# Sums of squares of both value heads in the even slot, output projection one slot later, taps of two convolutions alternated

## What was changed

The squares of both heads get a buffer each, and TensorE takes both heads' sums in the even slot after them, with one scaling on ScalarE and one root on GpSimd for the pair. The output projection moves from slot s+1 to slot s+2, and the adding on VectorE from s+2 to s+3. The split of the output weights moves one slot later on ScalarE and VectorE. VectorE's three taps for v and three for q or k, which stood one convolution after the other, alternate, and the low part of the output weights, which stood between them, stands after both. The diff, cut:

```diff
...
@@ -106,7 +106,7 @@
         psA, psB, psT, psO, psR, psS = (bank(n) for n in ("psA", "psB", "psT", "psO", "psR", "psS"))
         psW = bank("psW", 2)
         psRv = psR[:, 0:QC * RW].rearrange("p (q c) -> p q c", c=RW)
-        ps_sums = psR[:, QC * RW:QC * RW + QC]
+        ps_sums = psR[:, QC * RW:QC * RW + NV * QC].rearrange("p (v q) -> p v q", v=NV)
         psQ = psS
         yT = psO[:, :]
         psWv = psW[:, :].rearrange("p (q o) -> p q o", o=HID)
@@ -571,9 +571,10 @@
                 subtract_decays(kk)
                 mask_decays(kk)
 
-            def rstd_of(u, par):
-                pool.wait_ge(ms_ready, u + 1)
-                pool.tensor_tensor(rstd[:, par, :], ms[:, par, :], half[:, 0:QC], ALU.pow).then_inc(rstd_ready, 1)
+            def rstd_of(p):
+                pool.wait_ge(ms_ready, p + 1)
+                pool.tensor_tensor(rstd[:, p % 2, :, :].rearrange("p v q -> p (v q)"), ms[:, :, :].rearrange("p v q -> p (v q)"),
+                                   half[:, 0:NV * QC], ALU.pow).then_inc(rstd_ready, 1)
 
 
             first_parts = solve_parts(0, 1)
@@ -602,8 +603,8 @@
                 else:
                     splits_ = list(splits)
                 for j in range(NU):
-                    if not (first and j == 0):
-                        rstd_of(i * NU + (j - 1), (j - 1) % 2)
+                    if j % NV == 0 and not (first and j == 0):
+                        rstd_of(i * NCH + j // NV - 1)
                     room = SLOT_NS
                     if n_qk == NCH:
                         if j in (6, 7):
...
@@ -784,15 +785,16 @@
                     mm = pe.transpose(psT[:, q * P:(q + 1) * P], conv[:, v, q * P:(q + 1) * P], ident[:, :])
                 mm.then_inc(v_tr, 1)
 
-            def sums_of(u):
-
-                pe.wait_ge(y_sq, u + 1)
-                pe.wait_ge(ms_ready, u)
-                for q in range(QC):
-                    for b in range(QB):
-                        t0 = q * P + b * T
-                        mm = pe.matmul(ps_sums[b * T:(b + 1) * T, q:q + 1], ysq[:, t0:t0 + T], ones[:, 0:1],
-                                       start=True, stop=True)
+            def sums_of(p):
+
+                pe.wait_ge(y_sq, NV * p + NV)
+                pe.wait_ge(ms_ready, p)
+                for v in range(NV):
+                    for q in range(QC):
+                        for b in range(QB):
+                            t0 = q * P + b * T
+                            mm = pe.matmul(ps_sums[b * T:(b + 1) * T, v, q:q + 1], ysq[:, v, t0:t0 + T], ones[:, 0:1],
+                                           start=True, stop=True)
                 mm.then_inc(sum_mm, 1)
 
             def apply_mix(u, v, c):
@@ -812,6 +814,8 @@
                     for n, (y, w) in enumerate(((y_hi[par], wo_hi), (y_lo[par], wo_hi), (y_hi[par], wo_lo))):
                         mm = pe.matmul(psWv[:, q, :], y[:, cols], w[:, v, :], start=(n == 0), stop=(n == 2))
                 mm.then_inc(out_mm, 1)
+
+            rows_of = [EARLY + 1]
 
             def period(i, n_qk, n_before):
 
@@ -836,22 +840,22 @@
                     z_proj(s, v, c * CH)
                     done = half_of(i, j, n_qk, n_before)
                     if done and done[1] == 1:
-                        pe.wait_ge(ms_ready, s - 1 if not first or j else 0)
+                        pe.wait_ge(ms_ready, max(s // NV - 1, 0))
                         prods_of(done[0], 0)
-                    before = half_of(i, j - 1, n_qk, n_before) if j else None
-                    if before and before[1] == 1:
-                        pe.wait_ge(rows_ev, before[0] + 2)
-                    if not (first and j == 0):
-                        sums_of(s - 1)
+                        rows_of[0] = done[0] + 2
+                    elif v == 0:
+                        pe.wait_ge(rows_ev, rows_of[0])
+                    if v == 0 and s:
+                        sums_of(s // NV - 1)
                     if j == 0:
                         pe.wait_ge(ld_mix, (i + 1) * (16 * QB * NV))
                     if j == NU - NV:
                         pe.wait_ge(ld_mix_end, (i + 1) * (16 * QB * NV))
                     apply_mix(s, v, c * CH)
-                    if not (first and j == 0):
-                        if j in (1, 2):
-                            pe.wait_ge(wo_ready, i * NV + j)
-                        out_proj(s - 1, 1 - v, 1 - v)
+                    if s >= NV:
+                        if j in (2, 3):
+                            pe.wait_ge(wo_ready, i * NV + j - 1)
+                        out_proj(s - NV, v, v)
 
                 for j in range(NU):
                     slot(j)
@@ -872,7 +876,8 @@
             v_proj(0, 0, 0)
             stage1_end(2 * NCH, AHEAD)
             run_periods(pe, period)
-            sums_of(NKH * NU - 1)
+            out_proj(NKH * NU - 2, 0, 0)
+            sums_of(NKH * NCH - 1)
             out_proj(NKH * NU - 1, 1, 1)
 
 
@@ -1094,12 +1099,12 @@
                 act.wait_ge(y_ready, u + 1 + 1)
                 act.wait_ge(out_mm, u)
                 act.activation(y_hi[par], yT, ACT.Copy).then_inc(y_high, 1)
-                act.wait_ge(sum_mm, u)
-                act.activation(ysq[:, :], yT, ACT.Square).then_inc(y_sq, 1)
-
-            def mean_square(u, par):
-                act.wait_ge(sum_mm, u + 1)
-                act.activation(ms[:, par, :], ps_sums, ACT.Copy, scale=1.0 / HD, bias=1e-6).then_inc(ms_ready, 1)
+                act.wait_ge(sum_mm, u // NV)
+                act.activation(ysq[:, par, :], yT, ACT.Square).then_inc(y_sq, 1)
+
+            def mean_square(p):
+                act.wait_ge(sum_mm, p + 1)
+                act.activation(ms[:, :, :], ps_sums, ACT.Copy, scale=1.0 / HD, bias=1e-6).then_inc(ms_ready, 1)
 
             def vz_high(n):
                 act.wait_ge(ld_wvz, (n + 1) * 16)
@@ -1159,12 +1164,12 @@
                         tap_half(i * NCH + (EARLY + c), v)
                     if n_qk == NCH and j in (6, 7):
                         qk_high_half(i + 3, j - 6)
-                    if j == 2 and not first:
+                    if j == 3 and not first:
                         wo_high(i, 1)
                     v_to_tokens(s)
                     gate(s)
-                    if not (first and j == 0):
-                        mean_square(s - 1, 1 - v)
+                    if v == 0 and s:
+                        mean_square(s // NV - 1)
                     if done and done[1] == 1:
                         rows_out(done[0], (EARLY - 1 + c) % 2, False)
                     if not last:
@@ -1173,7 +1178,7 @@
                     if j == EXP_SLOT and not last:
                         decay_exp(i + 1)
                         act.activation(small[0:1, 7:8], small[0:1, 4:5], ACT.Silu)
-                    if j == 0 and not first:
+                    if j == 1 and not first:
                         wo_high(i, 0)
 
                 for j in range(NU):
@@ -1192,7 +1197,7 @@
             stage1(2 * NCH, AHEAD, False, {AHEAD - 2: lambda: tap_v(0, 0)})
             run_periods(act, period)
             y_parts(NKH * NU - 1, 1)
-            mean_square(NKH * NU - 1, 1)
+            mean_square(NKH * NCH - 1)
 
 
             for j in range(FT):
@@ -1299,13 +1304,17 @@
                         tap(bufs[a], banks[a], taps_qk[:, a, :], n + 1).then_inc(
                             qk_chain if n < 2 else (q_conv, k_conv)[a], 1)
 
+            def v_tap_of(u, v, j):
+
+                if j == 1:
+                    dve.wait_ge(v_tap, u + 1)
+                else:
+                    dve.wait_ge(v_chain, u * 2 + j)
+                tap(conv[:, v, :], psA, taps_v[:, v, :], j).then_inc(v_chain if j < 3 else v_conv, 1)
+
             def conv_v(u, v):
-                dve.wait_ge(v_tap, u + 1)
                 for j in (1, 2, 3):
-                    if j > 1:
-                        dve.wait_ge(v_chain, u * 2 + j)
-                    ins = tap(conv[:, v, :], psA, taps_v[:, v, :], j)
-                    ins.then_inc(v_chain if j < 3 else v_conv, 1)
+                    v_tap_of(u, v, j)
 
             def gate_y(u):
                 dve.wait_ge(o_mm, u + 1 + 1)
@@ -1313,11 +1322,12 @@
                 dve.wait_ge(y_low, u + 1)
                 dve.tensor_tensor(yT, psO[:, :], gateT[:, :], ALU.mult).then_inc(y_ready, 1)
 
-            def add_out(u, par, quad):
-                dve.wait_ge(rstd_ready, u + 1)
+            def add_out(u):
+                par, quad = u % NV, u % NU // NV * QC
+                dve.wait_ge(rstd_ready, u // NV + 1)
                 dve.wait_ge(out_mm, u + 1 + 1)
                 for q in range(QC):
-                    last = dve.scalar_tensor_tensor(acc[:, quad + q, :], psWv[:, q, :], rstd[:, par, q:q + 1],
+                    last = dve.scalar_tensor_tensor(acc[:, quad + q, :], psWv[:, q, :], rstd[:, u // NV % 2, par, q:q + 1],
                                                     acc[:, quad + q, :], ALU.mult, ALU.add)
```

(56 more changed lines are left out.)

## What the kernel has to compute

```python
# B, T, HIDDEN = 128, 32, 256; NKH, NVH, HD, K = 16, 32, 128, 4
conv = silu(sum(w[None, :, j:j+1] * padded[:, :, j:j+T] for j in range(K)))  # q, k and v
q, k = l2norm(q), l2norm(k)               # each of 16 heads serves two v heads
o = scan(step, state0, (q, k, v, beta, decay))
y = o * silu(z)
y = y * rsqrt(mean(y * y, axis=-1) + 1e-6) * norm_w
out = einsum('btv,ov->bto', y, W_out)     # summed over all 32 v heads
x = x + out
```

## Where the time went without the edit

| | |
|---|---|
| median of three runs | 2531.83 us (2530.38 to 2533.01) |
| the profiled execution | 2531.5 us, its span 2529.7 us |
| TensorE matmul busy | 2409.2 us, 95% |
| VectorE busy | 1943.2 us, 77% |
| GpSimd busy | 1826.6 us, 72% |
| ScalarE busy | 1417.0 us, 56% |
| granted TensorE clock | 0.984 of full speed |
| chain that ended last | TensorE 69%, GpSimd 11%, issue 10%, VectorE 5% |

### One profiled run, no edit

The page is one execution under the profiler, slowest core; times in us unless marked ns, Lnnn a source line. Parts: engine busy times, 40 slices in busy tenths (PEclk is TensorE's granted clock), DMA queues, the critical chain, the costliest instruction groups (busy, mean ns, idle before and its releaser), DMA issues.

```text
span 2529.7 us, 71196 instructions
## 1 busy us (share of the span) xinstructions
PE 2409.2 (95%) x29120; PEld 2052.8 (81%) x29120; DVE 1943.2 (77%) x3293; ACT 1417.0 (56%) x2772; POOL 1826.6 (72%) x1824
## 2 busy tenths in 40 slices
PE   6759999999999999999999999999998889899998
PEld 5537888888888888888888888888887778688887
DVE  5667888888888888888888888888887678632221
ACT  5735666666666666666666666666664444323231
POOL 2687888888888888888888888888888962322232
PEclk9879999999999999999999999999999999999999
DMA  4211212121212121212121212121212011000000
GB/s 126 58 46 48 61 28 64 25 64 25 63 25 64 25 61 28 63 26 63 26 63 26 63 26 62 27 62 27 55 30 54 15 35 62 1 9 17 8 17 17
DMA packets 238867, 105.03 MB, mean 42 GB/s; under 512 B 218080, under 2 KB 227040, under 8 KB 234080
## 3 DMA queue, kind: packets, MB, share of 16 engines
q1 hardware_dynamic: 170832, 83.13, 12.7%
q10 hardware_dynamic: 67584, 17.05, 2.9%
q0 software_dynamic: 144, 0.52, 0.1%
HBM read 61.08 MB, written 39.58 MB: 40 GB/s over the span
## 4 chain that ended last, share of the span: by engine, by line
PE 69%; POOL 11%; issue 10%; DVE 5%; ACT 3%; DMA 1%; SPq 0%; POOLq 0%; ACTq 0%; DVEq 0%
PE psW L813 12%; PE psA L688 12%; PE psB L688 12%; PE psS L688 11%; PE psO L803 9%; PE psT L784 4%; POOL mixbuf L667 3%; PE psR L794 3%; POOL solve L237 2%; PE psR L736 2%; POOL step_tmp L235 2%; DVE conv L1289 2%; PE psR L742 1%; POOL rstd L576 1%; PE psW L890 1%
## 5 line engine op out<-in xcount | busy, mean ns | idle before, releaser
L1320 DVE SCALAR_TENSOR_TENSOR acc<-psW,rstd,acc 128x256 f32<-128x256 f32 x1024 | 424.6, 478 | 183.1 <-POOL rstd L576 107.1
L1289 DVE SCALAR_TENSOR_TENSOR conv<-psA,taps_v,conv 128x496 f32<-128x496 f32 (+2 forms) x768 | 549.4, 715 | 18.8 <-ACT conv L1067 0.7
L1289 DVE SCALAR_TENSOR_TENSOR conv_half<-psS,taps_qk,conv_half 128x496 f32<-128x496 f32 (+2 forms) x648 | 463.3, 715 | 15.2
L237 POOL TENSOR_TENSOR solve<-solve,step_tmp 128x62 f32<-128x62 f32 (+17 forms) x496 | 442.5, 892 | 38.9
L576 POOL TENSOR_TENSOR rstd<-ms,half 128x4 f32<-128x4 f32 x256 | 258.0, 1008 | 263.5 <-ACT ms L1102 263.4
L235 POOL TENSOR_TENSOR step_tmp<-solve 128x62 f32<-128x62 f32 (+17 forms) x496 | 408.9, 824 | 29.4
L813 PE MATMUL psW<-wo_hi,y_halves 128*128 128x256 f32 x2048 | 399.1, 293 | 4.3 <-DVE acc L1320 1.9
L803 PE MATMUL psO<-mixbuf,vtok 128*128 128x128 f32 x2048 | 298.5, 289 | 44.3 <-DMA mixbuf<-mix_d 24.2
L813 PEld LDWEIGHTS psW<-wo_hi,y_halves 128*128 128x128 f32 x2048 | 315.6, 190 | 7.6 <-DVE wo_lo L1336 5.6
L803 PEld LDWEIGHTS psO<-mixbuf,vtok 128*128 128x128 f32 x2048 | 250.2, 193 | 50.7 <-DMA mixbuf<-mix_d 24.6
L813 PE MATMUL psW<-wo_lo,y_halves 128*128 128x256 f32 x1024 | 289.1, 282 | 0.0
(11 more groups left out here) (262 smaller groups left out, 5594.0 us busy)
## 6 DMA issues: line engine op xcount, KB each, us to landing
prods_d<-rows ACTq DMA_DIRECT2D x128, 130.0 KB, 2.9
solve<-prods_d SPq DMA_DIRECT2D x16, 1040.0 KB, 7.3
mix_d<-solve SPq DMA_DIRECT2D x16, 1024.0 KB, 4.8
mixbuf<-mix_d SPq DMA_DIRECT2D x128, 112.0 KB, 3.4
wvz_in<-in_w_vz SPq DMA_DIRECT2D x16, 516.0 KB, 5.0
wqk_in<-in_w_qk SPq DMA_DIRECT2D x16, 260.0 KB, 2.7
acc<-in_x SPq DMA_DIRECT2D x8, 512.0 KB, 6.6
wo_in<-in_w_o SPq DMA_DIRECT2D x16, 256.0 KB, 5.2
```

Source lines behind the costliest of these rows:

```text
L237: lambda: eng.tensor_tensor(rows_, rows_, tmp, ALU.subtract))
L1289: return dve.scalar_tensor_tensor(d, s, w[:, TAPS - 1 - j:TAPS - j], d, ALU.mult, ALU.add)
L1320: last = dve.scalar_tensor_tensor(acc[:, quad + q, :], psWv[:, q, :], rstd[:, par, q:q + 1], acc[:, quad + q, :], ALU.mult, ALU.add)
```

## Forecast, written ahead of the run

TensorE was taken to bound the kernel: 49 us of waits in 13 periods and a few in the last two, less 7 of old waits and 5 of switches, gave 40 us more; forecast 2572 us, from 2546 to 2590.

## On the chip

Slower: a run takes 3.2% more time than it did.

The changed kernel took 2610.23 us (2609.6 to 2616.93, four runs) against 2531.18 us beside it: a ratio of 1.0318, 95% interval 1.0305 to 1.0331. It is slower by 79 us, where 40 us had been forecast; 2610 lies above the range.

The account below looks back on a forecast made before the run.

Parts of the forecast that it names:

- TensorE bounds the kernel, and the weights come too late for it: Where the change acts TensorE has almost no gaps; the output weights' low half, now behind both convolutions, makes it wait.
- The wait was put at 2.3 us in the third slot and 1.5 in the fourth: TensorE's wait for the output weights' low half: 3.8 us in each of 13 periods, 49 us.
- the sum: 49 us of waits and a few in the last two periods, less 7 of old waits, less 5 of switches: 40 us.
- The gain: On TensorE, one switch saved by pairing the sums: at most 0.1 us per pair, 0 to 12 us in 128 pairs, about 5.
- The alternated taps: On VectorE, relief of perhaps 0.2 us a slot, off the path.
- GpSimd's saved roots: GpSimd saves 128 roots, claimed not to be on the path here; no time put on it.
- those of before: TensorE's old waits for the output weights' low half, 0.27 us at one place, which go: 7 us saved.

## Afterwards

### Why the prediction was right in direction and too small

The main cause of the measured outcome: the low half of the output weights was moved on VectorE from between the two convolutions to behind all six taps, and TensorE waits for it twice in each period. The trace has 60.0 us of such waits where 1.4 us stood before, and at most of them TensorE's clock falls to its lower level. With this one operation put back behind the second tap and all else of the change kept, the kernel took 2517.2 us, in place of 2610.23, and is faster than before (2531.77 us beside it).

- *TensorE bounds the kernel, and the weights come too late for it.* Right: the 93 us that the one operation's place gives back are TensorE's waits and the clock with them.
- *The wait was put at 2.3 us in the third slot and 1.5 in the fourth.* It measured 2.76 and 2.84 us. In the third slot VectorE, which waits there for ScalarE, begins 1.64 us ahead of TensorE's mix, not 2.04 as before; this fits the shorter odd slot ahead. In the fourth the operation that makes the weights took 1.87 us and not 0.48. It began while a GpSimd operation of 2.35 us on SBUF tiles was under way and ended 0.28 us after it; without that the wait would be some 1.4 us, as forecast. With nine unused matmuls ahead of the wait VectorE came to this operation 1.4 us earlier after that of the third slot, it took 0.48 us, and by the rows TensorE would have waited some 1.5 us for it. In the six traces all 79 executions of this operation that took over 0.5 us began inside a GpSimd operation and ended 0.28 to 0.29 us after it; that GpSimd is the cause was read from the traces and not isolated by a run. The Trainium skill, SBUF — State Buffer, section "SBUF: two separate sides", says that a VectorE operation with two SBUF inputs and a GpSimd operation that reads SBUF exclude each other for a whole instruction. The 1.87 us agree; that the same operation took 0.48 us inside GpSimd's inverse roots, in the trace of before with 0.99 us of one still to run, doesn't fit "whole".
- *The step that failed: the sum took the wait as the only cost of waiting.* At 18 of the 19 waits of about 2.5 us from 300 to 1900 us the granted clock went to its lower level, at some 1.5 us of TensorE's time each; with two falls behind other stops of TensorE that is 31 us, put at nothing in the sum. With the wait filled by nine matmuls that nobody uses, the clock stayed up, and the kernel took 2577.44 us, 32.8 less, of which a shorter delay in the fourth slot (2.27 against 2.84 us) is a part. The Trainium skill, TensorE: Matmul & The Clock Gate, section "HAM oscillation — how this bites in real kernels", tells that waits between bursts of matmuls lower the clock for the burst that follows; the windows of the changed kernel agree, with 0.50 and 0.64 behind an idle stretch.
- *The gain was put at no more than 0.1 us per pair of slots.* It is 0.27 us: with the sums gone, the mix starts 0.23 us after the last gate matmul, not the 0.33 us assumed, the output projection follows 0.1 us sooner, and the second 32 sums cost 0.27 and not 0.36 us.
- *The alternated taps were put at 0.2 us a slot, off the path.* Six taps took 4.35 us before and 4.08 after; off the path they are.
- *GpSimd's saved roots were said to be off the path.* Nothing contradicts it: busy time of GpSimd fell by 43 us, and the kernel with only the weights moved back gained no more than the shorter slots and the new waits explain (a period of 125.3 us, against 126.7).

For a period in the middle: waits +5.2 us, clock +3.1, a later mix +0.3, shorter slots -2.2, together +6.4; thirteen such periods are 83 us, and some had one fall of the clock and not two. Forecast were +3.8 for waits, less 0.5 for those of before, nothing for the clock, and a gain of some 0.3. Luck has a part: waits that were 1.8 us longer a period and a gain that was 1.9 us larger nearly cancel, which helps the 2577.44 us with the clock kept up to lie inside the forecast range.

The weights' place alone does less in the old order: the kernel before with them behind both convolutions took 2569.54 us, 38 more, from waits of 1.25 and 1.97 us and a clock that stayed up except once. In the changed kernel the two waits are 5.60 us a period and not 3.22, and two falls of the clock come on top, 3.06 us: by these numbers, an estimate, that is most of the way from 38 us to the 93 us that lie between the changed kernel and the one with the weights moved back.

### What to carry to other kernels

A small operation that was just in time (0.27 us of wait in the trace) is a deadline: when an engine's order is rewritten, find who waits for each thing that moves, and move the small deadline ahead of long work. A wait on the engine that bounds the kernel is to be priced with the slower clock that can come with it: here at 18 of 19 idle stretches of about 2.5 us, at one of 13 of 1.7 us in the kernel before with the weights moved behind both convolutions. A speed-up of the bounding engine moves all its deadlines forward, so the old order of its suppliers can become too late: with VectorE's whole old order put back the kernel took 2540.03 us, not 2517.2.

### What the runs showed of the hardware that was not expected

- The lower clock often came when TensorE had already resumed work. In the third slot eight of the ten falls began 1.0 to 1.5 us after that (1.00 from 1263 to 1266 us, 0.65 and then 0.50 after) and two while TensorE still waited; in the fourth slot all eight began between 0.1 us before and 0.4 us after. Nineteen of the 20 falls took the same amount, 1.71 us of full clock summed over their windows, and one took 3.41.
- The length of an idle stretch did not decide alone. Of 13 stretches of 1.72 us in the kernel before with the weights behind both convolutions one had a fall, of 19 of about 2.5 us at the waits 18 had one; stops of 1.46 us were followed by a fall twice, and one of 2.49 us, in the kernel with the wait filled, was not.
- The same operation on VectorE, 128x256 with two SBUF inputs, took 473 to 478 ns in all 30 executions before and 473 to 2014 ns after; the long ones began while a GpSimd operation was under way.
